# Other places for GpSimd's shared splits, VectorE's third top-two search and the first loads in a macaron block kernel

## The diff under test

In pass 0 both shared splits go ahead of the split of the down weights, and this one waits for the first `comb`. In pass 2 the shared splits wait until the first low half of pass 3's transposed activations is written. In pass 2 parts 6 and 7 of the routing go behind experts 9 and 10 on VectorE. The first batch is loaded in four transfers of one tile each, tiles 0 and 2 from SyncE's queue and tiles 1 and 3 from ScalarE's, ahead of `ident` and `vec`, and the statistics wait for each tile.

```diff
-        x0_loaded = [sem(f"x0_loaded{h}") for h in range(2)]
+        x0_loaded = [sem(f"x0_loaded{t}") for t in range(T)]
...
         @block.sync
         def _(sp):
-            for h in range(2):
-                sp.dma_start(X[:, 0, 2 * h:2 * h + 2, :], x_half(0, h)).then_inc(x0_loaded[h], 16)
+            for t in (0, 2):
+                sp.dma_start(X[:, 0, t, :], x_tile(0, t)).then_inc(x0_loaded[t], 16)
             sp.dma_start(shared_gu, shared_gu_d).then_inc(shared_loaded, 16)
...
                 if s == 0:
                     if j == 0:
-                        pool.wait_ge(shared_down_lo_ready, 1)
+                        pool.wait_ge(pool_normed_ready, T)
...
             inv_std(POOL_NORM)
+            split_shared(0, 0)
+            split_shared(0, 1)
             pool.wait_ge(shared_down_hi_ready, 1)
+            pool.wait_ge(comb_ready, 1)
             g.tensor_tensor(shared_down_lo[:].rearrange("p s h -> p (s h)"), shared_down,
                             shared_down_hi[:].rearrange("p s h -> p (s h)").bitcast(f32),
                             ALU.subtract).then_inc(shared_down_lo_ready, 1)
-            split_shared(0, 0)
-            split_shared(0, 1)
...
             inv_std(7)
+            pool.wait_ge(actT_lo_ready, KH * 3 + 1)
             split_shared(2, 0)
             split_shared(2, 1)
...
+            for t in (1, 3):
+                act.dma_start(X[:, 0, t, :], x_tile(0, t)).then_inc(x0_loaded[t], 16)
             act.dma_start(ident[:, :], ident_d).then_inc(ident_loaded, 16)
...
                 for t in tiles:
+                    if q == 0:
+                        dve.wait_ge(x0_loaded[t], 16)
                     v.bn_stats(stats[:, q, t, :], src[:, b, t, :]).then_inc(bn_done, 1)
...
             for h in range(2):
-                dve.wait_ge(x0_loaded[h], 16)
                 take_stats(0, X, (2 * h, 2 * h + 1))
...
             split_actT(3, [1])
-            expert(2, 8)
-            combine_weights(2, 6, 8)
-            experts(2, 9, EC)
-            combine_weights(2, 8, PARTS)
+            experts(2, 8, EC)
+            combine_weights(2, 6, PARTS)
             times_comb(2, 0, 4)
```

More of the change, by code:

```diff
@@ L334, in macaron_kernel, with x_tile @@
         block = ctx.enter_context(nc.Block())
-        def x_half(b, h):
-            return x_d[b].rearrange("(t p) h -> p t h", p=P)[:, 2 * h:2 * h + 2, :]
+        def x_tile(b, t):
+            return x_d[b].rearrange("(t p) h -> p t h", p=P)[:, t, :]
         @block.sync
         def _(sp):
-            for h in range(2):
-                sp.dma_start(X[:, 0, 2 * h:2 * h + 2, :], x_half(0, h)).then_inc(x0_loaded[h], 16)
+            for t in (0, 2):
+                sp.dma_start(X[:, 0, t, :], x_tile(0, t)).then_inc(x0_loaded[t], 16)
             sp.dma_start(shared_gu, shared_gu_d).then_inc(shared_loaded, 16)
```

## The computation

```python
h = _layernorm(x)                                   # x: (2, 512, 256)
def _L0_ffn_ref(x, router_w, shared_gate, shared_up, shared_down, w_gate, w_up, w_down):
    flat = x.reshape(-1, 256)
    shared_out = sigmoid(flat @ shared_gate.T) * (flat @ shared_up.T) @ shared_down.T
    weights = softmax(flat @ router_w.T)            # 8 experts
    top_w, top_idx = jax.lax.top_k(weights, 2)
    comb = zeros_like(weights).at[arange(N)[:, None], top_idx].add(top_w)
    he = sigmoid(xb @ wg) * (xb @ wu)               # bf16, all 8 experts, 176 wide
    de = einsum('nei,ehi->neh', he, wd)
    return x + shared_out + (comb[:, :, None] * de).sum(axis=1)
x = x + 0.5 * _L0_ffn_ref(_layernorm(x), ...)
x = x + _L0_attn_ref(_layernorm(x), ...)
x = x + 0.5 * _L0_ffn_ref(_layernorm(x), ...)
```

## The kernel as it stood

| what | value |
|---|---|
| median of 3 runs | 198.44 us |
| profiled execution: its time, its span | 198.79 us, 197.0 us |
| TensorE busy | 184.5 us (94% of the span) |
| VectorE busy | 152.5 us (77%) |
| ScalarE busy | 112.6 us (57%) |
| GpSimd busy | 68.4 us (35%) |
| TensorE in the chain that ended last | 71% of the span |
| granted TensorE clock | full in all 40 slices |

### Its profile

One profiled execution on the slowest core, in us unless ns is written; L12 is line 12 of the kernel. 1 busy time (PEld: TensorE's weight loads), 2 busy tenths in 40 slices (PEclk: granted clock), 3 DMA queues, 4 the chain that ended last, 5 costly groups with the idle time before them and its releaser, 6 DMA issues.

```text
span 197.0 us, 3054 instructions
## 1 busy us (share of the span) xinstructions
PE 184.5 (94%) x1014; PEld 129.1 (66%) x1014; DVE 152.5 (77%) x368; ACT 112.6 (57%) x198; POOL 68.4 (35%) x96
## 2 busy tenths in 40 slices
PE   7789969989898998999999999999999998999994
PEld 2345538944443897898448898898988446874393
DVE  1898887988859979899446999475867996877943
ACT  3258768757597234468456352437865776667500
POOL 3778964261167210610545110545005810041000
PEclk9999999999999999999999999999999999999999
DMA  5999940000000000000000000000000000011003
GB/s 162 295 247 222 391 182 0 2 0 3 0 0 2 2 3 0 0 0 0 0 3 0 0 0 3 2 0 2 3 0 0 0 0 0 3 40 68 0 3 107
DMA packets 4351, 8.59 MB, mean 44 GB/s; under 512 B 496, under 2 KB 2672, under 8 KB 4080
## 3 DMA queue, kind: packets, MB, share of 16 engines
q1 hardware_dynamic: 3328, 6.16, 8.5%
q0 software_dynamic: 720, 2.16, 5.6%
q10 hardware_dynamic: 288, 0.08, 0.2%
HBM read 9.51 MB, written 1.05 MB: 54 GB/s over the span
## 4 chain that ended last, share of the span: by engine, by line
PE 71%; DVE 8%; issue 5%; ACT 2%; DVEq 0%
PE bank L1313 18%; PE bank L1386 11%; PE bank L1371 10%; PE bank L1443 9%; PE bank L1326 8%; PE bank L1357 5%; PE bank L1409 4%; PE bank L1397 4%; PE bank L1280 3%; DVE inner L918 2%; DVE mixed L918 2%; ACT sig_bf L623 1%; ACT hT L567 1%; DVE delta L959 1%; DVE e_inv L962 1%
## 5 line engine op out<-in xcount | busy, mean ns | idle before, releaser
L1326 PE MATMUL bank<-actT_bf,expert_gu 128*128 128x512 bf16 x176 | 42.6, 380 | 2.1 <-DVE inner L918 0.9
L623 ACT ACTIVATE sig_bf<-bank 128x512 bf16<-128x512 f32 x44 | 26.0, 597 | 16.3 <-PE bank L1326 14.3
L1326 PEld LDWEIGHTS bank<-actT_bf,expert_gu 128*128 128x128 bf16 x176 | 15.7, 98 | 24.9 <-DVE inner L918 3.8
L372 POOL TENSOR_TENSOR rstd<-var_eps,minus_half 128x2 f32<-128x2 f32 x16 | 11.6, 724 | 21.9 <-DVE var_eps L842 19.3
L1443 PE MATMUL bank<-val_hi,silu_hi 128*128 128x256 f32 x64 | 18.4, 288 | 0.0
L1443 PE MATMUL bank<-val_hi,silu_lo 128*128 128x256 f32 x64 | 18.1, 283 | 0.0
L1443 PE MATMUL bank<-val_lo,silu_hi 128*128 128x256 f32 x64 | 18.1, 283 | 0.0
L918 DVE TENSOR_TENSOR inner<-sig_bf,bank 128x512 bf16<-128x512 bf16 x22 | 14.7, 684 | 2.5 <-ACT sig_bf L623 1.9
L1037 DVE TENSOR_TENSOR inner<-inner,bank 128x512 f32<-128x512 f32 x16 | 10.4, 684 | 6.9 <-ACT inner L689 6.9
L918 DVE TENSOR_TENSOR mixed<-sig_bf,bank 128x512 bf16<-128x512 bf16 x22 | 14.7, 681 | 1.3 <-ACT sig_bf L623 1.2
L689 ACT ACTIVATE inner<-bank 128x512 f32<-128x512 f32 x16 | 9.0, 599 | 10.2 <-PE bank L1313 8.6
(11 more groups left out here) (130 smaller groups left out, 439.7 us busy)
## 6 DMA issues: line engine op xcount, KB each, us to landing
expert_gu<-in_expert_gu POOLq DMA_DIRECT2D x3, 384.0 KB, 5.3
X<-in_key SPq DMA_DIRECT2D x1, 1024.0 KB, 6.6
val_stage<-in_val SPq DMA_DIRECT2D x1, 1024.0 KB, 9.4
result<-X SPq DMA_DIRECT2D x3, 256.0 KB, 2.2
expert_down<-in_expert_down POOLq DMA_DIRECT2D x1, 704.0 KB, 7.3
X<-in_x SPq DMA_DIRECT2D x2, 256.0 KB, 3.8
X<-in_x SPq DMA_DIRECT2D x1, 512.0 KB, 8.4
kv_w<-in_rkv SPq DMA_DIRECT2D x1, 512.0 KB, 3.5
```

Of the source, the lines that this page charges most:

```text
L372: g.tensor_tensor(rstd[:, q, 0, tiles], var_eps[:, q, 0, tiles], minus_half[:, tiles], ALU.pow).then_inc(rstd_ready, 1)
L623: a(sig_bf[:, n % 2, :], ring_bank(n, 0)[:, :], ACT.Sigmoid).then_inc(act_read_ring, 1)
L1326: last = mm(ring_bank(n, side)[:, :], expert_gu[:, c, side, k, :], actT_bf[:, j % 2, k, :], start=(k == 0), stop=(k == KH - 1))
```

## Timing with the edit

Change in run time: +1.3%.

The kernel after takes 201.51 us, median of 4 runs (199.2 to 201.78), against 198.42 us before (198.3 to 198.62): a ratio of 1.0134, 95% interval 1.0077 to 1.019. It is slower, where 197.5 us was predicted. The four executions had mean granted TensorE clocks of 0.999 (199.2 us), 0.991 (201.47 and 201.56) and 0.983 (201.78); before it was 0.999 to 1.0 in the executions whose clock is on record. The profiled execution of after is the quickest, 199.2 us with a span of 197.4 us, so its trace shows the least of the loss.

A forecast was written before the change was run, and what follows sets the result against it. TensorE is busy for 94% of the span, so only its gaps can be won: 0.6 (pass 0) + 0.1 (pass 2) + 0.2 (start) = 0.9 us off 198.44, predicting 197.5 us, between 196.8 and 198.4.

The forecast's parts named there:

- The start: Kernel start: single tiles on two queues land a little sooner than the transfer of two tiles, statistics start on the first; 0.2 us.
- The forecast's own way to a slower kernel: Pass 2's late `comb` costs 0.7 us, transfers land 0.3 us later, pass 0's gain is lost: 199.2 us; chance of slower 0.06.
- Pass 0 (the first feed-forward pass): Write of `comb` runs without GpSimd's split beside it, saving about 0.7 us, of which 0.6 us arrives at TensorE.
- a gain of 0.3 us by the quicker normalisation: Pass 2: normalisation takes about 0.4 us instead of 0.77, bringing the next transposes and sigmoids forward by about 0.3 us.
- `comb` about 0.5 us late by the search behind experts 9 and 10: Pass 2: products wait for sigmoids, the search of about 0.7 us stands whole before `comb`, about 0.5 us later than possible.
- a gain of 0.1: Pass 2 net at the transposes of `comb`: quicker normalisation and late search nearly cancel, gaining 0.1 us.

## Looking back

### Why the prediction was wrong

The main cause of the measured outcome is that the four transfers of one tile take the first two places on both queues. `ident`, the matrix that TensorE's first transposes need, is thereby issued third on ScalarE's queue, at 1.65 us instead of 0.73. There it lands 5.7 to 8.2 us after its issue instead of 3.0 to 3.4, and TensorE stands idle for it. The four transfers alone made the kernel before slower by 3.8 us (202.14 against 198.34 us), and with the old loads put back the changed kernel took 197.85 us. The forecast was 197.5 us, and 201.51 us were measured.

**The start: "Single tiles on two queues should land a little sooner ... 0.2 us". This step failed.** The tiles did land sooner, 0.9 us even (first statistics at 3.48 us instead of 4.39). The step left out the loads that share ScalarE's queue: it never asked when `ident` and `vec` would land once two tiles went ahead of them. In the quickest execution, 199.2 us, TensorE idled 0.63 us for `ident` and 1.58 us for a copy that VectorE held back while it waited for `vec`; its first shared product came 0.86 us late. A trace of the changed kernel with the wait for `vec` moved away, in a 201.77 us execution, shows a much longer wait: TensorE idled 3.81 us for `ident`, its granted clock fell to 0.50 within that and came back at about 15 us, and the same product came 3.45 us late. No trace of the changed kernel itself in one of its slower executions was taken; that `ident` held it too is read from its clocks of 0.983 to 0.991 and from the traces of these neighbours. The forecast's own way to a slower kernel missed it as well: there the transfers landed 0.3 us later, `ident` did not occur, and its two prices of 0.7 and 0.3 us on 198.44 make 199.4 us, where it said 199.2.

**The wait for `vec` isn't what decides.** With it moved behind the fourth expert product the time stayed at 201.46 us. Where it stands it does hold TensorE (1.58 us in the quickest execution; 1.44 us, behind 2.65 us for `ident`, in the trace of the four transfers alone), but taking it away gained nothing in the medians: in the trace without it `ident` landed after 8.2 us instead of 6.9. A small share of the loss can't be ruled out with four executions of each.

**The clock is the smaller part.** With 22 opening matmuls instead of 14, which shorten TensorE's idle time before `ident`, the kernel with the moved wait took 200.46 us instead of 201.46; the intervals overlap a little. Its two executions at full clock took 200.16 and 200.27 us and its two at 0.991 took 200.65 and 200.95, so the clock was worth about 0.6 us there, and 1.3 us at most against 201.46. The full-clock executions are still 2.3 to 2.4 us above 197.85 us, and that is put down to the direct wait; four executions, none of the full-clock ones traced, give these sizes only roughly.

**It isn't the order on ScalarE's queue.** Two more kernels, both with the wait for `vec` moved, show it. With `ident` put ahead of tiles 1 and 3, `ident` landed in 2.5 us, but tile 3 then came at 8.0 us and the kernel took 203.27 us. With all four tiles on SyncE's queue and `ident` and `vec` alone on ScalarE's, tiles 2 and 3 came at 7.3 and 9.6 us, and it took 203.8 us. In all these traces the loads that SyncE and ScalarE issued by 1.2 us land within about 4 us, and those issued from 1.6 to 2.7 us need 5.5 us or more, on either queue. Before the change two transfers of two tiles, `ident` and `vec`, two issues on each queue, were all out by 1.2 us; with four tile transfers one of the five loads that TensorE's first transposes need goes out at 1.6 us or later. The Trainium skill, DMA: Bandwidth & Descriptors, section "Issuing engines are not separate DMA queues", says that transfers started by different engines run on the same 16 DMA engines and interleave, and that several issuers save only issue time. The trace agrees, as moving the late issue from ScalarE's queue to SyncE's didn't cure it (`ident` in at 7.3 to 9.9 us or tile 3 at 8.0 us, against tile 3 at 9.6 us).

What exactly the late ones stand behind stays open. The DMA engines are nearly full by then, before the change and after it (mean busy share 0.82 and 0.91 from 2 to 4 us, above 1.0 from 4 to 8 us), so the bytes issued ahead are as good a candidate as the time of issue. With GpSimd's loads of 256 and 384 KB held back `ident` still took 6.0 us, landing with SyncE's 384 KB of shared weights, issued at the same moment; holding back SyncE's later loads wasn't tried.

**Pass 0 (the first feed-forward pass): the write of the routing weights `comb`, freed of GpSimd's split beside it, 0.7 us saved, 0.6 of it on TensorE. Right.** The write took 0.69 us instead of 1.42, and TensorE gained 0.75 us between its first shared product of this pass and that of the next batch (13.35 us between them instead of 14.10). The Trainium skill, SBUF — State Buffer, section "Terms", says that VectorE and GpSimd take turns at one port pair and that the loser is blocked for the whole instruction. This trace agrees for the write of `comb`: before, the write began at 24.35 us, GpSimd's split ended at 25.23, and the write ended 0.54 us after that, most of the 0.69 us that it takes alone, while the split kept its 1.27 us. Not every instruction of VectorE is held so: in the trace of the changed kernel the write of `actT_lo` at 23.99 us, which reads a PSUM bank, lies wholly beside the split (23.61 to 24.89 us) and takes its usual 0.69 us.

**Pass 2 (the first pass of the last feed-forward block): a gain of 0.3 us by the quicker normalisation. Failed.** It did get as quick as forecast (0.41 us instead of 0.77), but it wasn't what the transposes waited for: TensorE ran expert products up to them and began them at 157.26 us, without a wait, as it had begun them at 157.08 before. VectorE spent half of the gain on a wait of 0.19 us for a sigmoid. With GpSimd's two changes of order alone, the loads and the search as before, the stretch from the first shared product of the second batch in the first block to the transposes of `comb` in pass 2 shrank by 0.08 us, and the transposes of the normalised tiles themselves took 1.04 us instead of 1.11.

**Pass 2: `comb` about 0.5 us late by the search behind experts 9 and 10. Right in mechanism, off in size.** The products waited for their sigmoids (0.51 us idle), as forecast, and the search stood whole behind them. In the two traces that differ by the search alone `comb` was written 0.73 us later, but its transposes came only 0.38 us later, as about 0.4 us had lain between `comb` and its transposes; TensorE waited 0.33 us. The forecast let all of its 0.5 us arrive. As the first half of the sum didn't come, the net was a loss: 0.34 us in the trace where a gain of 0.1 had been put. That 0.1 doesn't come out of its own terms either: they are 0.3 us for the normalisation, at most 0.17 us for the earlier products (162.9 against 163.07) and 0.5 us of delay, which come to nothing. Putting the search back as well took the kernel from 197.85 to 197.57 us.

Without the loads the sum would have been 0.75 - 0.30 = 0.45 us, from the trace of the changed kernel with the old loads (the two stretches there are 13.35 and 138.56 us, against 14.10 and 138.26 before); 0.49 us were measured (198.34 to 197.85).

### What to carry to other kernels

When loads are split or moved to another queue at the start, list every load that the first instructions of each engine need, with its new place and time of issue, not only the one that is split: here the queue's other small load decided. Compare landing times by time of issue across all queues; here two more transfers pushed a needed load to a later place. And before the gain of a quicker instruction is counted, see whether its consumer had an idle row ahead of it; where it has none, as at pass 2's transposes, nothing arrives.

### What the runs showed of the hardware

- A 64 KB load (`ident`) issued at 0.73 us landed after 2.5 to 3.4 us, and the same load issued at 1.65 us after 5.7 to 8.2 us, in kernels whose other loads were the same in total. A 128 KB tile issued by 1.2 us was in at about 3 us, and tiles issued at about 1.6 and 2.1 us were in at 7.3 and 9.6 us.
- The profiled execution can be the least typical: the same program spread from 199.2 to 201.78 us, with clocks from 0.999 to 0.983, and the profile was of the quickest. The kernel before stayed within 198.2 to 199.12 us.
- TensorE's granted clock fell to the 1.2 GHz level at about 8 us, when TensorE had been idle since its opening matmuls ended at 6.1 us, and was back at 2.4 GHz at about 15 us; after 0.63 and 1.58 us of idle time in the quickest execution it stayed at 2.4 GHz.
- VectorE's write of `comb` took 1.42 us beside a split on GpSimd and 0.69 us without one, while the write of `actT_lo`, which reads a PSUM bank, took 0.69 us wholly beside the same split. The split took 1.27 to 1.28 us in both cases.
